# Eight-core decoder layer pair: two weight loads of the self attention issued from ScalarE's queue instead of SyncE's

## The chip, the cores and the metric

The kernel runs on the 8 cores of one Trainium2 chip, each with its own four of 32 sequences and all of the weights. Nothing passes between the cores. The time is that of the device, in microseconds, of the slowest core; times with a core's number beside them come from the profile of one execution.

## The reference

x (32, 64, 256) goes through two layers one after the other; ctx (32, 64, 256) is the context of the cross attentions. With all biases, scales and masks left out:

```python
# layer 0: 16 heads of 16
q, k, v = split(layernorm(x) @ w_qkv)                  # self attention, masked
x = x + attention(q, k, v) @ w_ao
q, (k, v) = layernorm(x) @ w_q, split(ctx @ w_kv)      # cross attention, masked
x = x + attention(q, k, v) @ w_co
x = x + gelu(layernorm(x) @ w1) @ w2
# layer 1: twice a cross attention with 16 heads of 128 and one bias key, then an MLP
for i in (1, 2):
    x = x + attention(layernorm(x) @ wq_i, ctx @ wk_i, ctx @ wv_i) @ wo_i
x = x + gelu(layernorm(x) @ w_fc1) @ w_fc2
```

## The kernel before

**Units and pieces.** The weights stand in DRAM as a row of units (w_units), each [128, 1024] fp32, 512 KB; those of self.k and self.q fill half of one, 256 KB. self.vo holds the value and the output weights of the self attention, cross.kv and cross.qo the four of layer 0's cross attention, kv.0 to kv.15 and qo.0 to qo.15 those of layer 1 by pairs of heads, w1 and w2 those of the MLPs. A unit is loaded into one of 5 buffers named stage. ScalarE then writes ring_hi, the unit rounded to fp32r (the steps called hi), and GpSimd, for some units VectorE, writes ring_lo, what the rounding lost (the steps called lo). TensorE multiplies in three parts, hi x hi, hi x lo and lo x hi (three_halves, L242). kv.0 alone is used plain from stage (L876). The pair ring_hi and ring_lo lies in one of 9 slots.

**Order.** What each engine does, and in which order, stands in a table written by hand (ORDER, one text for each of SP, PE, ACT, DVE, POOL); a loop on each engine goes through its text and calls step. Every step waits on semaphores for just what it reads and for the space that it writes. An engine works in order, so that what stands behind a waiting step waits too; this holds for SP, which issues every load: a load waits until its stage buffer is free, and then the transfer runs by itself on the core's 16 DMA engines.

**Numbers of units.** UNITS is the list of the loads in their order on SP. The number n of a unit in it decides three things: its row in DRAM, its stage buffer n % 5 (free when ring_lo of unit n - 5 is written, or, for kv.0, after its last use) and its ring slot n % 9 (hi waits for the last use of unit n - 9):

```python
UNITS = [st[1:] for st in named("SP", "load")]
...
before = UNITS[n - STAGES]
if before in PLAIN:
    wait_used(sp, before)
else:
    lo_wait(sp, before)
```

**The first 40 us.** SP issues x, a mask, self.k, the small vectors, self.q, self.vo, bv_raw, kv.0, the context c, kv.1. VectorE and GpSimd make the statistics of x (rstd.0 by pow on GpSimd) and z; TensorE runs warming multiplications (warm) and turns z into hT (turn.0). Q0.1.p and K0.1.p are the projections of the self attention, S0, E0, T0, O0 its scores, exponentials, transposes and sums over v, ctx0 and out0.1 its output; K.g and V.g are keys and values of layer 1, put between them on TensorE. On GpSimd follow, after lo.self.q: mask.1, bv (a difference of two bias rows, which SP stores to a scratch in DRAM in 16 copies, bv_store, and loads again as bv_rel, once it has landed), lo.self.vo, bias_keys, lo.c, lo.kv.1, then x_bias, which adds the first output bias to x and waits for the transfer rows.1 (384 KB), then lo.kv.2 and lo.cross.kv. TensorE's step K0.2.0 waits for this last one. The turn of self attention's output into the next norm (add.0, turn.1) comes behind it.

The lines of the profile: 437 the load of x, 442 small, 445 masks, 448 rows, 458 the units, 463 and 474 bv_store and bv_rel; 543 hi, 492 lo on GpSimd, 502 bv, 514 x_bias; 580 T0 on ScalarE, 583 its ctx0.

Of the kernel before, what the change touches and what calls it, by code (L numbers as in the profile page):

```python
# [22 lines left out]
ACT = mybir.ActivationFunctionType  # L23
# [9 lines left out]
KD = D // P  # L33
# [11 lines left out]
DMA = 16  # L45
# [22 lines left out]
for _name, _n in (  # L68
# [22 lines left out]
"SP": """  # L91
    x masks.1 load.self.k small.0 load.self.q load.self.vo bv_raw load.kv.0 c load.kv.1 bv_store rows.0 small.1 load.cross.kv bv_rel.0 load.kv.2
    rows.1 bv_rel.1 load.kv.3 masks.2 load.kv.5 load.kv.4 bv_rel.2 load.cross.qo bv_rel.4 load.kv.6 load.kv.7 bv_rel.5 load.kv.8 bv_rel.3 load.w2.0.0
# [15 lines left out]
"ACT": """  # L109
    hi.self.k hi.self.q turn.0 Q0.1.0 Q0.1.1 hi.self.vo hi.c K.0 hi.kv.1 E0.1.0 T0.1.0 hi.cross.kv E0.1.1 hi.kv.2 T0.1.1 E0.1.2 K.1 T0.1.2 ctx0.1.0  # L110
    E0.1.3 T0.1.3 hi.kv.3 ctx0.1.1 hi.kv.4 hi.kv.5 hi.cross.qo K.2 K.3 turn.1 hi.kv.6 Q0.2.0 Q0.2.1 K.4 E0.2.0 hi.kv.7 K.5 T0.2.0 E0.2.1 T0.2.1 E0.2.2
# [37 lines left out]

UNITS = [st[1:] for st in named("SP", "load")]  # L150
LO_BY_DVE = {st[1:] for st in named("DVE", "lo")}
# [95 lines left out]
def build(nc, dram, out):  # L247
    with ExitStack() as ctx:
# [175 lines left out]
        def with_zero_key(st):  # L424

            return s_bank(st)[:, 0:B * KEYS].rearrange("p (b n) -> p b n", n=KEYS)

        block = ctx.enter_context(nc.Block(name="layers"))

        @block.sync  # L430
        def _(sp):
            yv = out.rearrange("(t p) d -> p t d", p=P)

            def step(st):
# [3 lines left out]
                elif kind == "c":  # L438
                    sp.dma_start(c_raw[:, :, :], dram["cT"].rearrange("p (k t) -> p k t", k=KD)).then_inc(c_loaded, DMA)
                elif kind == "small":  # L440
# [8 lines left out]
                elif kind == "load":  # L449
                    n = UNITS.index(key)  # L450
                    if n >= STAGES:
# [4 lines left out]
                        else:  # L456
                            lo_wait(sp, before)
                    sp.dma_start(stage[n % STAGES][:, 0:WIDTHS[key]], dram["w_units"][n, :, 0:WIDTHS[key]]).then_inc(unit_loaded[n % STAGES], DMA)
                elif kind == "bv_raw":
                    sp.dma_start(bv_raw[:, :, :], dram["bv_xv"]).then_inc(bv_loaded, DMA)  # L460
                elif kind == "bv_store":
                    sp.wait_ge(set_up_by_pool.sem, set_up_by_pool.after(("bv",)))
                    sp.dma_start(dram["bv_scratch"].rearrange("c (h n) -> h c n", n=HD1), bv_raw[:, 0, :].unsqueeze(1).to_broadcast([LAYERS * NH, COPIES, HD1]))\
                        .then_inc(bv_stored, DMA)
                elif kind == "bv_rel":
                    chunk = key[0]
                    if chunk == 0:
                        sp.wait_ge(bv_stored, DMA)
                    if chunk >= BV_SLOTS:

                        before = [("V", (chunk - BV_SLOTS) * BV_CHUNK + i) for i in range(BV_CHUNK)]
                        sp.wait_ge(dve_took.sem, max(dve_took.after(st) for st in before))
                    n = BV_CHUNK * 2 * HD1
                    sp.dma_start(bv_rel[chunk % BV_SLOTS][:, :],
                                 dram["bv_scratch"][:, chunk * n:(chunk + 1) * n].unsqueeze(1).to_broadcast([COPIES, P // COPIES, n]))\
                        .then_inc(bv_rel_loaded[chunk % BV_SLOTS], DMA)
                elif kind == "y":
                    sp.wait_ge(x_added.sem, x_added.after((5, key[0])))
                    sp.dma_start(yv[:, key[0], :], x[:, key[0], :]).then_inc(y_stored, DMA)
# [50 lines left out]
        def _(act):  # L530
            def step(st):
                kind, key = st[0], st[1:]
                if kind == "hi":
                    hi, lo, whole = pieces(key)
# [643 lines left out]
```

## Time and profile before

| what | value |
|---|---|
| time, median of 3 runs | 210.56 us (210.37 to 211.5) |
| profiled execution | 210.2 us |
| span of its slowest core, core 1 | 208.4 us |
| spans of the 8 cores | 204.0 to 208.4 us |
| TensorE busy | 194.9 us, 93% of the span |
| VectorE, ScalarE, GpSimd busy | 137.4, 133.5, 105.1 us |
| moved by the DMA engines | 27.91 MB, mean 134 GB/s |
| loads of units of 512 KB | 43, median 5.0 us from issue to landing |

The span is the time from a core's first instruction to its last in the profiled execution; that execution's own time is 1.8 us longer. Busy shares are means over the whole span; the first 40 us, which this case is about, look different from the rest. The chain of waits follows the work that ended last back to its releasers; a transfer in it is counted from its issue to its landing.

### The profile page before, as it was taken

Reading aid. Unit: us, or ns where it says so; the run is one execution under the profiler, and the core shown is the slowest. Engines: PE = TensorE matmul, PEld = TensorE weight load, DVE = VectorE, ACT = ScalarE, POOL = GpSimd, SP = SyncE. Lnnn points to the kernel's source line nnn. Section 1 sums busy time; section 2 is a strip of 40 time slices with the busy share of each in tenths; the row PEclk is TensorE's granted clock in tenths of the full one; section 3 lists DMA queues with packets and bytes.
Section 4 is the critical chain, followed back from the end, with each engine's and each line's share of the span. In section 5 each row is a group of like instructions: output and inputs, shape, how many; then the busy total and the mean of one; then the engine's idle time right before and its main releaser. Section 6 shows DMA issues by size and latency. Waiting matters only on the chain.

```text
span 208.4 us, 4484 instructions; the slowest of 8 cores (204.0 to 208.4 us)
## 1 busy us (share of the span) xinstructions
PE 194.9 (93%) x1766; PEld 183.3 (88%) x1766; DVE 137.4 (66%) x309; ACT 133.5 (64%) x263; POOL 105.1 (50%) x65
## 2 busy tenths in 40 slices
PE   7699988999978899999999999999999999989894
PEld 7597868989777889988999999998999999979894
DVE  2579984778873988884855647359474656637781
ACT  2455662775778189547687978778467896761830
POOL 3318387196716937378035491387903448005820
PEclk9999996999999999999999999999999999999999
DMA  5988995801775174686301305963634120300001
GB/s 101 304 216 184 254 287 157 234 2 54 218 250 189 49 241 166 252 148 186 126 3 53 153 0 187 301 166 112 197 104 152 57 96 2 104 0 0 3 2 50
DMA packets 9813, 27.91 MB, mean 134 GB/s; under 512 B 1184, under 2 KB 2496, under 8 KB 9792
## 3 DMA queue, kind: packets, MB, share of 16 engines
q1 hardware_dynamic: 9792, 27.62, 45.5%
q8 instruction: 14, 0.23, 0.4%
q14 instruction: 7, 0.06, 0.1%
HBM read 27.09 MB, written 0.52 MB: 133 GB/s over the span
## 4 chain that ended last, share of the span: by engine, by line
PE 74%; DMA 9%; DVE 5%; POOL 4%; ACT 3%; SPq 1%; issue 1%; DVEq 0%; ACTq 0%
PE fill L242 42%; PE acc L242 14%; PE C L1044 7%; DMA rows_sb<-in_rows 5%; PE S L1023 4%; POOL ring_lo L492 3%; DMA stage<-in_w_units 3%; PE PT L1033 2%; DMA bv_scratch<-bv_raw 2%; PE PT L908 1%; PE S L949 1%; DVE ring_lo L662 1%; DVE v L766 1%; ACT kT_early L593 1%; PE PT L959 1%
## 5 line engine op out<-in xcount | busy, mean ns | idle before, releaser
L492 POOL TENSOR_TENSOR ring_lo<-stage,ring_hi 128x1024 fp32r<-128x1024 f32 (+1 forms) x38 | 91.6, 2425 | 61.6 <-ACT ring_hi L543 61.5
L543 ACT ACTIVATE ring_hi<-stage 128x1024 fp32r<-128x1024 f32 (+1 forms) x44 | 45.0, 1040 | 10.5 <-DMA stage<-in_w_units 9.7
L242 PE MATMUL fill<-hT_hi,ring_hi 128*128 128x256 f32 x108 | 31.8, 299 | 1.0 <-DVE hT_lo L686 0.6
L242 PE MATMUL fill<-hT_hi,ring_lo 128*128 128x256 f32 x108 | 30.0, 282 | 0.0
L242 PE MATMUL fill<-hT_lo,ring_hi 128*128 128x256 f32 x108 | 28.5, 282 | 0.0
L790 DVE SCALAR_TENSOR_TENSOR ctxT_lo<-C,small_sb,ctxT_hi 128x256 fp32r<-128x256 f32 x32 | 14.0, 478 | 17.8 <-ACT ctxT_hi L614 17.8
L242 PEld LDWEIGHTS fill<-hT_hi,ring_hi 128*128 128x128 f32 x108 | 20.5, 190 | 2.2 <-DVE hT_lo L686 0.9
L499 POOL TENSOR_TENSOR rstd<-mv,power 128x1 f32<-128x1 f32 x12 | 6.6, 554 | 27.7 <-DVE mv L646 27.5
L242 PEld LDWEIGHTS fill<-hT_hi,ring_lo 128*128 128x128 f32 x108 | 20.6, 191 | 0.0
L242 PE MATMUL fill<-c_hi,ring_hi 128*128 128x256 f32 x64 | 19.3, 302 | 1.1 <-DVE v L766 0.6
L242 PEld LDWEIGHTS fill<-hT_lo,ring_hi 128*128 128x128 f32 x108 | 19.8, 191 | 0.0
L593 ACT ACTIVATE kT_early<-fill,bk_rel 128x256 f32<-128x256 f32 x28 | 11.7, 472 | 11.8 <-PE fill L242 9.5
L242 PE MATMUL fill<-ring_hi,c_hi 128*128 128x256 f32 x64 | 19.0, 297 | 0.1
L242 PE MATMUL fill<-c_hi,ring_lo 128*128 128x256 f32 x64 | 18.6, 291 | 0.0
L242 PE MATMUL fill<-c_lo,ring_hi 128*128 128x256 f32 x64 | 18.6, 291 | 0.0
L242 PE MATMUL fill<-ring_lo,c_hi 128*128 128x256 f32 x64 | 18.2, 284 | 0.0
L242 PE MATMUL fill<-ring_hi,c_lo 128*128 128x256 f32 x64 | 18.2, 284 | 0.0
L1044 PE MATMUL C<-blocks,v 128*128 128x128 f32 x128 | 16.9, 275 | 1.0 <-DVE ctxT_lo L790 1.0
L614 ACT ACTIVATE ctxT_hi<-C,small_sb 128x256 fp32r<-128x256 f32 x32 | 13.4, 472 | 5.8 <-PE C L1044 5.5
L1044 PEld LDWEIGHTS C<-blocks,v 128*128 128x128 f32 x128 | 15.6, 191 | 1.2 <-ACT blocks L608 1.2
L595 ACT ACTIVATE q<-fill,small_sb 128x256 f32<-128x256 f32 x32 | 13.4, 471 | 4.8 <-PE fill L242 4.7
L608 ACT ACTIVATE blocks<-PT 64x256 f32<-64x256 f32 x32 | 12.1, 378 | 6.2 <-PE PT L1033 5.7
(130 smaller groups left out, 497.1 us busy)
## 6 DMA issues: line engine op xcount, KB each, us to landing
stage<-in_w_units SPq DMA_DIRECT2D x43, 512.0 KB, 5.0
bv_rel<-bv_scratch SPq DMA_DIRECT2D x8, 256.0 KB, 6.7
stage<-in_w_units SPq DMA_DIRECT2D x2, 256.0 KB, 5.5
rows_sb<-in_rows SPq DMA_DIRECT2D x1, 512.0 KB, 6.5
rows_sb<-in_rows SPq DMA_DIRECT2D x1, 384.0 KB, 10.5
x_sb<-in_x SPq DMA_DIRECT2D x1, 256.0 KB, 3.4
c_raw<-in_cT SPq DMA_DIRECT2D x1, 256.0 KB, 8.4
bv_scratch<-bv_raw SPq DMA_DIRECT2D x1, 256.0 KB, 3.4
```

The costliest lines, as they stand in the source:

```text
L242: done = pe.matmul(out, weights(a, part), moving(b, part), start=(first and n == 0), stop=(last and n == len(products) - 1))
L492: pool.tensor_tensor(lo, whole, hi.bitcast(F32), ALU.subtract).then_inc(unit_lo[False].sem, 1)
L499: pool.tensor_tensor(rstd[:, t:t + 1], mv[:, t, 1:2], power[:, t:t + 1], ALU.pow).then_inc(rstd_done.sem, 1)
L543: act.activation(hi, whole, ACT.Copy).then_inc(unit_hi.sem, 1)
L593: last = act.activation(dst[:, odd, :, 0:SEQ], by_seq(src), ACT.Identity, bias=bk_rel[:, 2 * g + odd:2 * g + odd + 1])
L595: last = act.activation(dst[:, odd, :], src, ACT.Identity, bias=col("bq1", 2 * g + odd))
L608: last = act.activation(blocks[g % 2][part, :, :, part].rearrange("p e t q -> p t e q"), pt[part, :, :, :], ACT.Copy)
L614: act.activation(ctxT[g % CTX_SLOTS][0][:, odd, :], C[:, odd * T:(odd + 1) * T], ACT.Identity, bias=col("xv1", 2 * g + odd)).then_inc(ctx_ ...
L790: dve.scalar_tensor_tensor(ctxT[g % CTX_SLOTS][1][:, odd, :], C[:, odd * T:(odd + 1) * T], col("xv1", 2 * g + odd), ctxT[g % CTX_SLOTS][0] ...
L1023: last = pe.matmul(s_bank(st)[odd * SEQ:(odd + 1) * SEQ, b * KEYS:(b + 1) * KEYS], q[g % Q_SLOTS][:, odd, tok], kT[g % KV_SLOTS][:, odd, b ...
L1033: last = pe.transpose(PT[:, first:first + P], probs[g % 2][:, t * P:(t + 1) * P], const("ident"))
L1044: last = pe.matmul(C[:, first:first + P], v[g % KV_SLOTS][:, t, odd * HD1:(odd + 1) * HD1], blocks[g % 2][:, odd, t, :], start=True, stop= ...
```

## The change

ScalarE's text begins with load.self.k and load.self.vo, which are gone from SP's. UNITS now takes the loads of ScalarE first, so the numbers of self.q and self.vo are swapped: self.vo is 1, self.q is 2, all others keep theirs. The rest of the change makes helpers of two issues (load_unit, load_context) and ties the wait for the stored bv to the first bv_rel of the text, which is bv_rel.0 as before.

```diff
--- before.py
+++ after.py
@@ -89,7 +89,7 @@
 
 ORDER = {
 "SP": """
-    x masks.1 load.self.k small.0 load.self.q load.self.vo bv_raw load.kv.0 c load.kv.1 bv_store rows.0 small.1 load.cross.kv bv_rel.0 load.kv.2
+    x masks.1 small.0 load.self.q bv_raw load.kv.0 c load.kv.1 bv_store rows.0 small.1 load.cross.kv bv_rel.0 load.kv.2
     rows.1 bv_rel.1 load.kv.3 masks.2 load.kv.5 load.kv.4 bv_rel.2 load.cross.qo bv_rel.4 load.kv.6 load.kv.7 bv_rel.5 load.kv.8 bv_rel.3 load.w2.0.0
     load.w1.0.0 load.w1.0.1 rows.2 load.w2.0.1 load.kv.9 load.qo.0 load.kv.10 load.qo.1 load.kv.11 load.qo.2 load.qo.5 load.qo.3 bv_rel.6 load.kv.12
     load.qo.4 load.qo.6 load.qo.7 load.kv.13 load.kv.14 load.qo.8 load.qo.9 load.kv.15 load.qo.10 bv_rel.7 load.qo.12 load.qo.11 load.qo.13
@@ -107,7 +107,7 @@
     out.15.1 warm.12 turn.5 warm.5 up.1.0 up.1.1 up.1.2 down.1.0.1 up.1.3 down.1.0.0 down.1.1.0 down.1.2.0 down.1.1.1 down.1.2.1 down.1.3.0 down.1.3.1
 """,
 "ACT": """
-    hi.self.k hi.self.q turn.0 Q0.1.0 Q0.1.1 hi.self.vo hi.c K.0 hi.kv.1 E0.1.0 T0.1.0 hi.cross.kv E0.1.1 hi.kv.2 T0.1.1 E0.1.2 K.1 T0.1.2 ctx0.1.0
+    load.self.k load.self.vo hi.self.k hi.self.q turn.0 Q0.1.0 Q0.1.1 hi.self.vo hi.c K.0 hi.kv.1 E0.1.0 T0.1.0 hi.cross.kv E0.1.1 hi.kv.2 T0.1.1 E0.1.2 K.1 T0.1.2 ctx0.1.0
     E0.1.3 T0.1.3 hi.kv.3 ctx0.1.1 hi.kv.4 hi.kv.5 hi.cross.qo K.2 K.3 turn.1 hi.kv.6 Q0.2.0 Q0.2.1 K.4 E0.2.0 hi.kv.7 K.5 T0.2.0 E0.2.1 T0.2.1 E0.2.2
     hi.kv.8 T0.2.2 E0.2.3 hi.w1.0.1 T0.2.3 hi.w1.0.0 ctx0.2.0 K.6 hi.w2.0.0 ctx0.2.1 K.7 K.8 turn.2 hi.kv.9 hi.w2.0.1 up.0.0 hi.kv.10 up.0.1 hi.qo.0
     up.0.2 up.0.3 hi.qo.2 hi.qo.1 K.9 hi.kv.11 turn.3 hi.qo.3 K.10 Q.0 Q.1 S.0 S.1 K.11 T.0 Q.2 PV.0 hi.qo.4 S.2 T.1 Q.3 hi.qo.5 PV.1 T.2 S.3 Q.4 PV.2
@@ -147,7 +147,7 @@
     return [st for st in STEPS[engine] if st[0] in kinds]
 
 
-UNITS = [st[1:] for st in named("SP", "load")]
+UNITS = [st[1:] for st in named("ACT", "load") + named("SP", "load")]
 LO_BY_DVE = {st[1:] for st in named("DVE", "lo")}
 WIDTHS = {u: UNIT // 2 if u in (("self", "k"), ("self", "q")) else UNIT for u in UNITS}
 
@@ -425,6 +425,15 @@
 
             return s_bank(st)[:, 0:B * KEYS].rearrange("p (b n) -> p b n", n=KEYS)
 
+        def load_context(engine):
+
+            engine.dma_start(c_raw[:, :, :], dram["cT"].rearrange("p (k t) -> p k t", k=KD)).then_inc(c_loaded, DMA)
+
+        def load_unit(engine, u):
+
+            n = UNITS.index(u)
+            engine.dma_start(stage[n % STAGES][:, 0:WIDTHS[u]], dram["w_units"][n, :, 0:WIDTHS[u]]).then_inc(unit_loaded[n % STAGES], DMA)
+
         block = ctx.enter_context(nc.Block(name="layers"))
 
         @block.sync
@@ -436,7 +445,7 @@
                 if kind == "x":
                     sp.dma_start(x[:, :, :], dram["x"].rearrange("p (t d) -> p t d", t=NT)).then_inc(x_loaded, DMA)
                 elif kind == "c":
-                    sp.dma_start(c_raw[:, :, :], dram["cT"].rearrange("p (k t) -> p k t", k=KD)).then_inc(c_loaded, DMA)
+                    load_context(sp)
                 elif kind == "small":
                     part = (slice(0, EARLY_SMALL), slice(EARLY_SMALL, n_small))[key[0]]
                     sp.dma_start(small[:, part], dram["small"][:, part]).then_inc((small_loaded, late_small_loaded)[key[0]], DMA)
@@ -455,7 +464,7 @@
                             wait_used(sp, before)
                         else:
                             lo_wait(sp, before)
-                    sp.dma_start(stage[n % STAGES][:, 0:WIDTHS[key]], dram["w_units"][n, :, 0:WIDTHS[key]]).then_inc(unit_loaded[n % STAGES], DMA)
+                    load_unit(sp, key)
                 elif kind == "bv_raw":
                     sp.dma_start(bv_raw[:, :, :], dram["bv_xv"]).then_inc(bv_loaded, DMA)
                 elif kind == "bv_store":
@@ -464,7 +473,7 @@
                         .then_inc(bv_stored, DMA)
                 elif kind == "bv_rel":
                     chunk = key[0]
-                    if chunk == 0:
+                    if st == named("SP", "bv_rel")[0]:
                         sp.wait_ge(bv_stored, DMA)
                     if chunk >= BV_SLOTS:
 
@@ -530,7 +539,13 @@
         def _(act):
             def step(st):
                 kind, key = st[0], st[1:]
-                if kind == "hi":
+                if kind == "load":
+
+                    assert UNITS.index(key) < STAGES
+                    load_unit(act, key)
+                elif kind == "c":
+                    load_context(act)
+                elif kind == "hi":
                     hi, lo, whole = pieces(key)
                     if key == ("c",):
                         act.wait_ge(c_loaded, DMA)
```

On ScalarE, at its start, before (ring_0 is self.k, ring_1 self.q, ring_2 self.vo, by their numbers):

```order
L529 UNCONDITIONAL_BRANCH [waits barrier_Pool_Activation_PE_DVE_SP_release]
L543 ACT_TABLE_LOAD
L543 ACTIVATE ring_0_hi<-stage_0 128x512 [waits unit_0_loaded]
L543 ACTIVATE ring_1_hi<-stage_1 128x512 [waits unit_1_loaded]
L553 ACTIVATE hT_hi<-fill_0,small_sb 128x256 [waits fill_full,small_loaded]
L553 ACTIVATE hT_hi<-fill_1,small_sb 128x256 [waits h_done,fill_full]
...
L543 ACTIVATE ring_2_hi<-stage_2 128x1024 [waits unit_2_loaded]
```

and with the change:

```order
L538 UNCONDITIONAL_BRANCH [waits barrier_Pool_Activation_PE_DVE_SP_release]
L435 DMA stage_0<-in_w_units 128x512
L435 DMA stage_1<-in_w_units 128x1024
L558 ACT_TABLE_LOAD
L558 ACTIVATE ring_0_hi<-stage_0 128x512 [waits unit_0_loaded]
L558 ACTIVATE ring_2_hi<-stage_2 128x512 [waits unit_2_loaded]
L568 ACTIVATE hT_hi<-fill_0,small_sb 128x256 [waits fill_full,small_loaded]
L568 ACTIVATE hT_hi<-fill_1,small_sb 128x256 [waits h_done,fill_full]
...
L558 ACTIVATE ring_1_hi<-stage_1 128x1024 [waits unit_1_loaded]
```

Two issues stand ahead of the table load; the work behind them has the same order, with the slots 1 and 2 swapped.

On SP, from the row behind the store of bv to kv.3, before (stage_0 is loaded with cross.kv, stage_1 with kv.2, stage_2 with kv.3):

```order
L448 DMA rows_sb<-in_rows 128x256
L442 DMA small_sb<-in_small 128x164
L458 DMA stage_0<-in_w_units 128x1024 [waits unit_lo_by_dve]
L474 DMA bv_rel_0<-bv_scratch 128x1x512 [waits bv_stored]
L458 DMA stage_1<-in_w_units 128x1024 [waits unit_lo_by_pool]
L448 DMA rows_sb<-in_rows 128x768
L474 DMA bv_rel_1<-bv_scratch 128x1x512
L458 DMA stage_2<-in_w_units 128x1024 [waits unit_lo_by_pool]
```

and with the change:

```order
L457 DMA rows_sb<-in_rows 128x256
L451 DMA small_sb<-in_small 128x164
L435 DMA stage_0<-in_w_units 128x1024 [waits unit_lo_by_dve]
L483 DMA bv_rel_0<-bv_scratch 128x1x512 [waits bv_stored]
L435 DMA stage_1<-in_w_units 128x1024 [waits unit_lo_by_pool]
L457 DMA rows_sb<-in_rows 128x768
L483 DMA bv_rel_1<-bv_scratch 128x1x512
L435 DMA stage_2<-in_w_units 128x1024 [waits unit_lo_by_pool]
```

The order is the same. The semaphore that kv.2's load into stage_1 waits for is the same one too, unit_lo_by_pool, but the buffer held self.q before and holds self.vo now, so the value waited for is that of lo.self.vo, two of GpSimd's signals later in the program (mask.1 and bv lie between); kv.3's load into stage_2 now waits for lo.self.q.

## Rows read from the trace of the kernel before

**Rows 1.** Spans and mean granted TensorE clock of the cores.
```profile
core 0: 206.1 us, clock 1.000
core 1: 208.4 us, clock 0.992
...
core 3: 207.5 us, clock 1.000
...
core 7: 204.0 us, clock 0.999
```

**Rows 2.** Chain of waits, core 0: start, length (us), what, count.
```profile
2.59 6.91 DMA stage<-in_w_units
...
33.47 3.07 PE fill L242 x24
```

**Rows 3.** Chain of waits, core 7.
```profile
2.59 5.09 DMA stage<-in_w_units
...
31.58 3.07 PE fill L242 x24
```

**Rows 4.** Chain of waits, core 1.
```profile
2.12 0.43 SPq L442
...
2.59 5.83 DMA stage<-in_w_units
...
16.20 10.49 DMA rows_sb<-in_rows
...
28.04 4.66 POOL ring_lo L492 x2
...
32.84 4.59 PE fill L242 x24
```

**Rows 5.** Windows, core 1: busy by engine, granted clock, DMA share, GB/s.
```profile
0.00:2.00 2.00, 0.95 (x4) 0.95 (x5) 0.20 (x4) 1.27 (x1) 1.39 (x6) 1.00 0.05 5
0.00:8.41 8.41, 5.91 (x32) 5.72 (x33) 2.91 (x12) 1.91 (x2) 2.46 (x8) 1.00 0.73 174
4.00:5.00 1.00, 1.00 (x6) 1.00 (x6) 0.81 (x3) 0.00 (x0) 0.04 (x1) 1.00 0.46 94
7.00:8.00 1.00, 0.25 (x2) 0.25 (x3) 0.45 (x1) 0.52 (x1) 0.00 (x0) 1.00 1.10 349
18.00:20.00 2.00, 1.83 (x14) 1.83 (x15) 1.93 (x4) 1.67 (x3) 1.49 (x3) 1.00 1.01 173
30.00:36.00 6.00, 4.48 (x35) 4.16 (x36) 2.96 (x8) 1.80 (x3) 5.01 (x3) 0.73 0.56 159
```

**Rows 6.** Timeline, core 1: start, length (us), engine, line, [idle before, releaser].
```profile
6.89 0.63 ACT L543 ACTIVATE ring_hi<-stage 128x512 fp32r<-128x512 f32 x1 [4.88 <-DMA stage<-in_w_units]
...
7.75 0.55 PE L917 MATMUL fill<-small_sb,z 128*128 128x128 f32 x3 [1.44 <-DMA small_sb<-in_small]
...
15.59 0.56 SPq L458 DMA_DIRECT2D stage<-in_w_units  x1
...
15.67 2.36 POOL L492 TENSOR_TENSOR ring_lo<-stage,ring_hi 128x1024 fp32r<-128x1024 f32 x1 [4.22 <-ACT ring_hi L543]
...
23.96 1.06 ACT L543 ACTIVATE ring_hi<-stage 128x1024 fp32r<-128x1024 f32 x1
...
25.56 0.60 ACT L580 ACTIVATE probsT<-PT 128x512 f32<-128x512 f32 x1 [0.55 <-PE PT L959]
...
37.96 2.94 ACT L543 ACTIVATE ring_hi<-stage 128x1024 fp32r<-128x1024 f32 x3
```

**Rows 7.** Transfers, core 1, issued at 3.1, 14.9, 15.6: KB, us to landing.
```profile
stage<-in_w_units SPq DMA_DIRECT2D x1, 512.0 KB, 7.0
...
bv_rel<-bv_scratch SPq DMA_DIRECT2D x1, 256.0 KB, 7.2
...
stage<-in_w_units SPq DMA_DIRECT2D x1, 512.0 KB, 8.3
```

**Rows 8.** Timeline of GpSimd, core 0.
```profile
27.76 4.72 POOL L492 TENSOR_TENSOR ring_lo<-stage,ring_hi 128x1024 fp32r<-128x1024 f32 x2
```

## Prediction

> **What bounds the kernel now.** I read the spans of the cores first, then the chain of waits of three cores up to 60 us, then the windows of the first 36 us, and last the single transfers with their landing times. The spans [rows 1] run from 204.0 to 208.4 us; core 1 ends last and is the only one of them with a granted clock visibly under 1. The profiled execution took 210.2 us, so 1.8 us lie around the span; the three timed runs have a median of 210.56, 0.36 us above it. Below, the sum is made against 210.2 and the 0.36 is added at the end.
>
> The change touches only the first 40 us, so the question is when each core gets through its start. Two chains compete there, and both end at the same instruction: the first matmul of K0.2.0, the cross attention's key projection, which waits for ring_lo of load.cross.kv.
> - Chain A, cores 0 and 7. The q unit is the last of the early data: it is issued at 2.59 and lands 6.91 us later on core 0, 5.09 us later on core 7 [rows 2, 3]. From there the chain is engine work without one transfer: ring_hi on ScalarE, ring_lo on GpSimd, 24 matmuls, the evacuations of Q0 on ScalarE, ring_hi and ring_lo of the value and output unit, then TensorE nearly without a break until K0.2.0 starts at 33.47 (core 0) and 31.58 (core 7). The distance from q's landing is 33.47 - 9.50 = 23.97 and 31.58 - 7.68 = 23.90: a constant.
> - Chain B, core 1. The rows transfer (rows.1) is issued at 16.20 and lands at 26.69; x_bias on GpSimd waits for it, and behind x_bias stand ring_lo of kv.2 and of cross.kv (4.66 us), so K0.2.0 starts at 32.84 [rows 4]. Chain A would have allowed 8.42 + 23.9 = 32.3; so B costs this core 0.5 us.
>
> Behind that instruction the cores do the same work: 206.1 - 33.47 = 172.6 us on core 0, 204.0 - 31.58 = 172.4 on core 7, but 208.4 - 32.84 = 175.6 on core 1. The difference of 3 us is not data: from 30 to 36 us TensorE was busy 4.48 of 6 us there and its granted clock was 0.73 on average, against 1.00 in every other window [rows 5]. It stood at its lower level, 1.2 instead of 2.4 GHz, for (1 - 0.73) x 2 x 6 = 3.2 us, and what follows a fall waits for it. The half clock is what makes core 1 the slowest.
>
> **The change, part by part.**
> 1. *SP issues two transfers fewer ahead of q.* One issue takes 0.43 us plus 0.04: small's goes out at 2.12, q's at 2.59 [rows 4]. In the changed kernel q goes out at 2.12, small where k was, k at about 0.75 and vo at about 1.2 on ScalarE (vo before at 2.59 + 0.47 = 3.06). What covers ScalarE's two issues (2 x 0.45 = 0.9 us): its first ring_hi starts at 6.89, after 4.88 us of idleness that the landing of k ends [rows 6]. Cost nothing; without that cover the 0.9 us would stand in front of chain A.
> 2. *vo comes ahead of q in the transfers.* Ahead of and with q stood x 256, masks 32, k 256, small 73 and q 256 KB, 873 KB. With vo beside them it is 1,385 KB (1,418 kB). Bounds for q's landing: at the mean rate up to it, 174 GB/s, the extra 512 KB (524 kB) take 3.0 us, less 0.47 for the earlier issue: +2.5. At the 349 GB/s that the engines reach at 7 to 8 us, all 1,418 kB take 4.1 us; next to nothing moves before 2 us (5 GB/s), so it can land at 6.1 at the earliest: -2.3 [rows 5]. I take -0.4, the issue time alone. The row nearest to it is the window that ends with q's landing: 8.41 us x 174 GB/s = 1,463 kB had moved by then, more than the 1,418 kB that will lie ahead of q. vo was thus nearly through as well; the 94 GB/s and the share of 0.46 at 4 to 5 us show engines that are not full while k, small and q are on their way; and what sets q's landing is the last of 16 engines and not the sum of bytes. The Trainium skill, "DMA: Bandwidth & Descriptors", section "Issuing engines are not separate DMA queues", says that starting transfers from several engines at once saves only the sequencer's time for starting them; by that the term would be -0.47 at most as well, and no run here shows it yet.
> 3. *x, small and k.* k now flows beside x, at most all of its 256 KB ahead of it: 0.75 us at 349 GB/s. TensorE's first transposes, the first use of x's statistics there, start at 7.75 and wait 1.44 us for small, not for z [rows 6]. Cost nothing; without small as cover it would be up to 0.75. small itself goes out 0.47 earlier.
> 4. *vo's earlier landing gives nothing.* It landed at 3.06 + 7.0 = 10.1 [rows 7]. Its ring_lo starts at 15.67, when GpSimd has waited 4.22 us for ring_hi [rows 6], and ring_hi, some 1 us long, stands behind Q0.1.1 in ScalarE's order: it started about 4.5 us after the landing.
> 5. *The slots of stage swap, and kv.2 gets a new wait.* The unit numbers come from the order of the loads, now ScalarE's first: vo is number 1 and q number 2. kv.2 (number 6) reuses slot 1. Before it waited for ring_lo of q, long done, and was issued at 15.59 [rows 6], right behind bv_rel.0. Now it waits for ring_lo of vo, which GpSimd ends at 18.03 [rows 6], so it goes out at 18.06: 2.45 us later. Behind it on SP stand rows.1 and bv_rel.1, then kv.3, which waited for just this ring_lo before and now has three issues more in front of it (3 x 0.47 = 1.4 us). rows.1 is on chain B. Bounds: 0, if the transfers queued in front keep the engines busy meanwhile, and +2.45, if its landing follows its issue. Nearest row: the DMA share is 1.01 at 18 to 20 us [rows 5], and bv_rel.0, ahead of kv.2 in both, lands 7.2 us after an issue right before kv.2's [rows 7], so at about 22, 4 us after the new issue of kv.2. The queue does not run dry; only engines that were through early with bv_rel.0 lose something. I take +0.4 on chain B.
> 6. *kv.2 itself* landed at 15.59 + 8.3 = 23.9 [rows 7]; ScalarE took it at 23.96 and idled 0.55 us before the next evacuation, T0.1.1 [rows 6]. A landing up to 0.6 later is free; beyond that chain A moves too, with T0.1.1, E0.1.2 and K.1 queued behind it on ScalarE.
> 7. *Ring slots.* hi.cross.qo (number 10) now waits for the last use of vo, out0.1, instead of q's. out0.1 is 12 matmuls, half of a row of 24 with 3.07 us [rows 2], so 1.5 us, and starts when the context before it is evacuated; the ring_hi in question is the last of three with 2.94 us together [rows 6], so it starts 1.96 us after that evacuation. Slack about 0.4, cost 0. If it failed, K.2's evacuation stands behind it. kv.6 now waits for q's last use, earlier than before.
>
> Sum: core 1, on chain B: the store of bv, which SP's later transfers stand behind, waits for GpSimd behind ring_lo of q and so follows q, so -0.4, then +0.4: 0. Core 0, on chain A: -0.4, since chain B has 0.9 us to spare on core 0 (ring_lo of cross.kv ends at 27.76 + 4.72 = 32.48 [rows 8], K0.2.0 starts at 33.47). The slowest core keeps its place: 210.2 + 0 = 210.2, and with the 0.36 of the median 210.5 us. Its own range: -1.0 to +1.0.
>
> **The rivals.**
> - *Slower I: the wait for ring_lo of vo.* If rows.1's landing follows its issue by more than the transfers in front cover, chain B decides on every core: on core 0 from 0.9 us more, on core 1 at once. With +1.5 to +2.45 on B and -0.4 for q core 1 gets +1.1 to +2.0: 211.7 to 212.6 us. For it: the chain of core 1 goes through this transfer, and the idle time of TensorE grows where core 1 already lost its clock, so a second core may pay the 3 us: core 3 would go from 207.5 to 210 or so and give 212.4. Against: the full queue at 18 to 20 us [rows 5]. Chance 0.18.
> - *Slower II: vo's bytes are served ahead of q's.* On each DMA engine the 48 KB of k and vo (768 KB in 16) then pass before q's 16 KB. q lands later by 1.0 to 2.5 us; from q on everything is constant, so 211.5 to 213.0. It decides as soon as q lands later: core 0 has nothing to spare on chain A, core 1 has 0.5 us. For it: the mean of 174 GB/s up to 8.41 is half of what follows. Against: 1,463 kB had moved by then. The Trainium skill, same page, section "Queues, rings and completion order", says that each DMA engine alternates between the queues it has work for; by that the short queue of ScalarE is through while SP's masks and small pass, which is this rival. Chance 0.10.
> - *Faster: the slow stretch is waiting, and two queues overlap it.* The 94 GB/s at 4 to 5 us is filled by k and vo, q lands 1 to 2.3 us earlier, the bv_store with it. Core 1 gains about 1 us by chain A, less on B, and where the gaps of TensorE shrink it keeps its clock; then core 3 (207.5 before) ends last with 1 less: 206.5 + 1.8 + 0.36 = 208.7. Range 207.5 to 209.4. Against: rows.1 comes after the same bytes as before, so chain B caps the gain: on core 0 at 0.9 us. Chance 0.27.
> - *Nothing of it acts*, as part of the forecast: k and vo were never what was waited for.
>
> **How the numbers follow.** Forecast 0.45 for a change within 0.5% (1.05 us, about what a measurement of this kernel can tell from no change), 0.27 for the faster rival, 0.28 for the two slower ones. The range goes from 208.7, the middle of the faster rival, to 212.3, inside both slower ones: about 0.1 is left out on either side.
>
> **What would show it.** In the changed kernel: q's landing on each core against 7.68, 8.42 and 9.50 on cores 7, 1 and 0 (step 2; the distance to K0.2.0 must stay 23.9 where chain A holds); the DMA share and rate of 3 to 6 us; SP's issue of kv.2 at the end of ring_lo of vo; the landing of rows.1 against 26.7 and whether x_bias waits for it (step 5); ScalarE's wait ahead of ring_hi of kv.2 (step 6) and of cross.qo (step 7); the granted clock at 32 to 36 us. I am wrong if q's landing moves by over 1 us either way, or rows.1 lands over 1 us later relative to q.

## The result and the profile after

The changed kernel took 212.19 us (median of 6 runs) beside 210.47 us for the kernel before (6 runs): a ratio of 1.0085, with a 95% interval of 1.0052 to 1.0117. It is slower by about 1.7 us. Runs in which a whole die was disturbed, which come with every kernel, are left out of all ratios (here one of the six of the change, 233.16 us), and of one experiment too few remained for a ratio. The profiled execution took 212.23 us, with these spans and granted clocks:

```profile
core 0: 208.7 us, clock 0.990
core 1: 206.3 us, clock 0.992
...
core 3: 209.4 us, clock 0.992
core 4: 210.4 us, clock 0.984
...
core 7: 210.4 us, clock 0.982
```

In [rows 1] core 7 was the quickest core with 204.0 us; now it ends last, together with core 4, and no core has its full clock any more. Core 1, slowest before, has gained 2.1 us. But which core ends last differs from one execution to the next: in five executions of the change it was core 4, 2, 6, 5 and 3 in turn. So neither a core's gain nor its loss between two single executions is the worth of the change. The mean of the eight spans is steadier; it rises from 206.1 to 208.4 us here. Core 7 is followed below because its loss can be told apart step by step.

The two chains of the prediction meet at K0.2.0 as before. The chain of waits of core 0 (start, length, what):

```profile
1.66 8.37 DMA small_sb<-in_small
...
10.07 1.07 PE fill L932 x4
11.14 2.78 PE PT L923 x14
...
18.87 2.38 POOL ring_lo L501
...
35.52 3.07 PE fill L242 x24
```

In [rows 2] the q unit heads this chain; here it is small, the table that the first transposes need, issued 0.46 us earlier (1.66 against 2.12) and landing 8.37 us later instead of 5.6. K0.2.0 starts at 35.52 instead of 33.47, and behind it almost nothing has changed: 208.7 - 35.52 = 173.2 us against 172.6. The rows "PE PT L923 x14" are filler matmuls (warm.7) that keep TensorE busy between the transposes and Q0. They were off the chain before. The chain of core 7:

```profile
1.65 8.72 DMA small_sb<-in_small
...
10.42 1.11 PE fill L932 x4
11.53 2.99 PE PT L923 x14
14.52 3.19 PE fill L242 x24
...
19.78 2.37 POOL ring_lo L501
...
22.16 0.34 SPq L435
...
22.54 8.85 DMA rows_sb<-in_rows
...
31.47 1.30 POOL x_sb L523
32.77 4.64 POOL ring_lo L501 x2
...
37.55 3.10 PE fill L242 x24
```

Here everything adds up: K0.2.0 goes from 31.58 [rows 3] to 37.55, by 5.97 us. ring_lo of q starts 3.28 us later (11.69 against 8.41). From it to ring_lo of vo it was 6.5 us on every core before (core 1: 15.67 [rows 6] less 9.14); now it is 19.78 - 11.69 = 8.09 us, 1.6 more. And ring_lo of vo ends at 22.15, from where core 0 needs 35.52 - 21.25 = 14.27 us to K0.2.0, which would be 36.4; it is 37.55, because SP issues kv.2 only at 22.16 and rows.1 behind it (chain B), 1.1 more. 3.3 + 1.6 + 1.1 = 6.0.

The 1.6 us are the clock. Windows of core 7 (window, its length, busy by engine, granted clock, DMA share, GB/s):

```profile
6.00:8.00 2.00, 0.02 (x1) 0.00 (x0) 1.12 (x4) 0.63 (x1) 0.54 (x2) 1.00 0.97 262
8.00:10.00 2.00, 0.00 (x0) 0.00 (x0) 1.42 (x3) 0.01 (x1) 0.53 (x2) 0.56 0.96 326
10.00:12.00 2.00, 1.58 (x8) 1.59 (x9) 0.53 (x2) 1.01 (x2) 0.31 (x1) 0.50 1.00 355
12.00:14.00 2.00, 2.00 (x11) 2.00 (x11) 1.49 (x4) 0.64 (x2) 1.84 (x3) 0.50 0.37 151
14.00:16.00 2.00, 2.00 (x15) 2.00 (x15) 0.00 (x0) 0.37 (x1) 0.00 (x1) 0.73 0.55 96
...
22.00:24.00 2.00, 1.72 (x13) 1.73 (x14) 1.93 (x4) 1.56 (x3) 1.60 (x3) 1.00 0.01 2
```

TensorE was busy for 0.02 us from 6 to 10 us, since its first fillers were through and small had not landed; before, it was busy for 1.89 of 2 us from 6 to 8 and 1.00 of 2 from 8 to 10 on this core. The same windows of the kernel before:

```profile
6.00:8.00 2.00, 1.89 (x17) 1.70 (x16) 1.20 (x3) 0.30 (x1) 0.00 (x0) 1.00 0.97 356
8.00:10.00 2.00, 1.00 (x9) 0.81 (x8) 1.07 (x3) 1.24 (x3) 1.51 (x2) 1.00 1.04 339
```

In the changed kernel the granted clock then fell to 0.50, its lower level of 1.2 GHz, for (1 - 0.56) x 2 x 2 + 2 + 2 + (1 - 0.73) x 2 x 2 = 6.8 us. At the full clock the transposes and the filler behind them took 2.22 us on core 0 before; by an estimate from that they would have ended at 10.42 + 2.22 = 12.64 on core 7, before ring_lo of q ends (12.96), and would have cost nothing. From 6 to 14 us the mean clock was 0.64 on core 7, 0.79 on six other cores, 0.95 on core 2, where it fell only in the matmuls of Q0 (24 in 4.54 us; 3.15 on core 0 before), and 1.00 on none; before it was 1.00 on all. Last row of core 7's table above: at 22 to 24 us the DMA engines had nothing to do (share 0.01), while kv.2 had just been issued.

What delayed the data shows in ScalarE's and VectorE's first rows of core 0 (start, length, engine, line, and in brackets the idle time before it and what ended that):

```profile
0.74 0.90 ACTq L435 DMA_DIRECT2D stage<-in_w_units  x2
...
7.05 0.43 DVE L657 BATCH_NORM_STATS2 stats<-x_sb 128x6 f32<-128x256 f32 x1 [6.01 <-DMA x_sb<-in_x]
7.21 0.63 ACT L558 ACTIVATE ring_hi<-stage 128x512 fp32r<-128x512 f32 x1 [4.26 <-DMA stage<-in_w_units]
...
10.07 1.07 PE L932 MATMUL fill<-small_sb,z 128*128 128x128 f32 x4 [3.15 <-DMA small_sb<-in_small]
...
11.47 1.27 POOL L501 TENSOR_TENSOR ring_lo<-stage,ring_hi 128x512 fp32r<-128x512 f32 x1 [2.55 <-ACT ring_hi L558]
```

x is issued at 0.74 in both kernels. In the mean of the eight cores small landed at 7.5 us before and lands at 9.3 now. The statistics of x, its first use, started at 3.42 to 4.15 us on the eight cores before (mean 3.7) and start at 4.71 to 7.05 now (mean 6.1). ring_lo of q started at 8.41 to 10.51 before (mean 9.35) and starts at 10.00 to 11.69 now (mean 10.84): 1.5 us later, although q was issued 0.47 earlier. The second queue is in the page's list of queues as q10:

```profile
q1 hardware_dynamic: 9504, 26.84, 40.5%
q10 hardware_dynamic: 288, 0.79, 1.7%
```

Its 0.79 MB are k and vo and nothing else.

### The profile page after: what moved, and what is told of

It is laid out like the page before. It is cut to its first block, busy times and chain, and to the rows that moved or that the text cites. A ratio compares the mean times of both kernels' runs of the same rounds, so it can differ in the third digit from the quotient of the medians.

```text
span 210.4 us, 4484 instructions; the slowest of 8 cores (206.3 to 210.4 us)
## 1 busy us (share of the span) xinstructions
PE 195.0 (93%) x1766; PEld 183.6 (87%) x1766; DVE 137.2 (65%) x309; ACT 134.0 (64%) x263; POOL 105.0 (50%) x65
## 4 chain that ended last, share of the span: by engine, by line
PE 76%; DMA 8%; DVE 5%; POOL 4%; ACT 3%; issue 1%; SPq 1%; DVEq 0%
PE fill L242 43%; PE acc L242 13%; PE C L1059 7%; PE S L1038 4%; DMA rows_sb<-in_rows 4%; DMA small_sb<-in_small 4%; POOL ring_lo L501 3%; PE PT L923 3%; PE PT L1048 2%; PE S L964 1%; DVE ring_lo L677 1%; DVE v L781 1%; ACT kT_early L608 1%; PE fill L932 1%; PE PT L974 1%
## 5 line engine op out<-in xcount | busy, mean ns | idle before, releaser
L242 PE MATMUL fill<-c_hi,ring_hi 128*128 128x256 f32 x64 | 18.7, 293 | 1.7 <-POOL ring_lo L501 1.1
L242 PE MATMUL fill<-c_hi,ring_lo 128*128 128x256 f32 x64 | 18.1, 282 | 0.0
L242 PE MATMUL fill<-c_lo,ring_hi 128*128 128x256 f32 x64 | 18.1, 282 | 0.0
L1059 PEld LDWEIGHTS C<-blocks,v 128*128 128x128 f32 x128 | 15.6, 191 | 1.2 <-ACT blocks L623 1.2
```

Of the source, the lines that this page charges most:

```text
L242: done = pe.matmul(out, weights(a, part), moving(b, part), start=(first and n == 0), stop=(last and n == len(products) - 1))
L1059: last = pe.matmul(C[:, first:first + P], v[g % KV_SLOTS][:, t, odd * HD1:(odd + 1) * HD1], blocks[g % 2][:, odd, t, :], start=True, stop= ...
```

## The experiments

Ratios are against the kernel before on the same chip, with 95% intervals. Loads issued in another order keep their unit numbers where the edit says so (`UNITS[0:3] = k, q, vo`), so that the slots of stage are those of the kernel before.

**The change itself, again** (e10_change_again).

> The change itself once more, beside the runs of before that the next three kernels are compared with: +0.5% to +1.2%.

Measured: 1.0094 [1.0056, 1.0132]. Statistics of x at 5.4 to 7.2 us, ring_lo of q at 10.0 to 11.6 us. The result stands.

**The two parts of the change apart** (e1_swap_only and e2_queue_only). The first is the kernel before, with vo and q only exchanging their numbers; the second is the change, with the numbers put back.

```
 e1_swap_only (before)
 UNITS = [st[1:] for st in named("SP", "load")]
+UNITS[0:3] = [("self", "k"), ("self", "vo"), ("self", "q")]

 e2_queue_only (change)
 UNITS = [st[1:] for st in named("ACT", "load") + named("SP", "load")]
+UNITS[0:3] = [("self", "k"), ("self", "q"), ("self", "vo")]
```

> All loads stay on SP in the order of before; only the unit numbers of self.q and self.vo are swapped, so kv.2 waits for ring_lo of vo. Theory A (the loss is the early data, whose bytes now share the DMA engines with vo): small lands at 6.4 to 8.6 us as before, ring_lo of kv.2's predecessor delays kv.2 by 2.4 us, rows.1 lands 0 to 1 us later; time against before within 0.3%. Rival B (the loss is the new wait of kv.2): the whole of the change's loss, +0.6% to +1.0%, is here, with rows.1 landing over 1 us later and x_bias waiting for it on most cores.

> ScalarE issues k and vo as in the change, but the numbers stay those of before (q 1, vo 2), so kv.2 waits for ring_lo of q. Theory A: most of the loss is here, +0.5% to +0.9%; x lands at 6 to 7 us, small at 8.6 to 10.4, TensorE idles over 2 us before the transposes and its clock is at half at some point from 8 to 13 us on most cores. Rival B: no loss, within 0.2% of before.

Measured: 1.0015 [0.998, 1.005] for the exchange, 1.0106 [1.0071, 1.0141] for the queue. The intervals don't touch: the loss comes with the queue, and the exchange alone costs 0.5% at the most. That the wait for ring_lo of vo is real and can still be covered is seen in the timeline of GpSimd, core 7 of e1_swap_only:

```profile
14.83 2.36 POOL L493 TENSOR_TENSOR ring_lo<-stage,ring_hi 128x1024 fp32r<-128x1024 f32 x1 [4.22 <-ACT ring_hi L544]
...
25.06 1.28 POOL L515 TENSOR_TENSOR x_sb<-x_sb,rows_sb 128x512 f32<-128x512 f32 x1 [3.35 <-DMA rows_sb<-in_rows]
26.29 4.70 POOL L493 TENSOR_TENSOR ring_lo<-stage,ring_hi 128x1024 fp32r<-128x1024 f32 x2
```

and of SP's queue, same core and kernel:

```profile
14.43 0.63 SPq L475 DMA_DIRECT2D bv_rel<-bv_scratch  x1
17.21 0.34 SPq L459 DMA_DIRECT2D stage<-in_w_units  x1
17.60 0.43 SPq L449 DMA_DIRECT2D rows_sb<-in_rows  x1
```

SP stands from 15.1 to 17.2 us, until the row of GpSimd at 14.83 ends. rows.1 lands at 25.0, the two ring_lo behind it end at 30.99, and K0.2.0 starts at 31.48 on this core: 0.5 us to spare, and the same time as before (31.58). Not every core has this cover. Chain of waits of core 0 of the same execution:

```profile
18.88 8.80 DMA rows_sb<-in_rows
...
33.81 4.55 PE fill L243 x24
```

ring_lo of vo ended at 18.48 there. With the 14.27 us of chain A K0.2.0 could have started at 32.75; behind rows.1 it started at 33.81, 1.1 us later, and this core ended last. Step 5 of the prediction is thus seen at work on one core of this execution, but over all runs it stays below what the ratio can tell.

In e2_queue_only, on the other hand, the beginning is the one of the changed kernel. Timeline, core 1:

```profile
5.89 0.43 DVE L658 BATCH_NORM_STATS2 stats<-x_sb 128x6 f32<-128x256 f32 x1 [4.86 <-DMA x_sb<-in_x]
...
9.74 1.12 PE L933 MATMUL fill<-small_sb,z 128*128 128x128 f32 x4 [3.41 <-DMA small_sb<-in_small]
...
10.96 1.26 POOL L502 TENSOR_TENSOR ring_lo<-stage,ring_hi 128x512 fp32r<-128x512 f32 x1 [3.19 <-ACT ring_hi L559]
```

**Which of the two units does it** (e3_k_only, e9_vo_behind_k). Both keep the numbers. In the first ScalarE issues k alone and SP issues vo behind q; in the second ScalarE issues vo too, but behind its ring_hi of k.

```
 e3_k_only (e2_queue_only)
-    x masks.1 small.0 load.self.q bv_raw load.kv.0 c
+    x masks.1 small.0 load.self.q load.self.vo bv_raw load.kv.0 c
-    load.self.k load.self.vo hi.self.k
+    load.self.k hi.self.k

 e9_vo_behind_k (e2_queue_only)
-    load.self.k load.self.vo hi.self.k
+    load.self.k hi.self.k load.self.vo
```

> ScalarE issues only k (256 KB), vo goes out on SP behind q, the numbers stay. Theory A (what counts is how many bytes share the engines with x and small): x has 256 KB beside it instead of 768, small lands near 7 to 8 us, no later than before, q too; within 0.3% of before. A rival (a second queue is slow by itself, whatever it carries): x lands as late as in the change, over 5.5 us, and the time is +0.5% or more.

> As e2_queue_only, but ScalarE issues vo only behind ring_hi of k, at 5 to 7 us, so that x, small and most of q have only k beside them, and ring_hi of k does not stand behind a wait as it did in e5_vo_late. Theory A: as e3_k_only, small lands at 5.5 to 8.6 us; time within 0.3% of before. Rival (k in a second queue with x is what costs): as e2_queue_only, +1%.

Measured: 1.0024 [0.9993, 1.0056] and 0.9989 [0.9931, 1.0048]. Both lie below the whole interval of e2_queue_only, from which e9_vo_behind_k differs in the issue time of one transfer, vo. Timeline of core 1 of e9_vo_behind_k, against the same core above:

```profile
4.59 0.43 DVE L658 BATCH_NORM_STATS2 stats<-x_sb 128x6 f32<-128x256 f32 x1 [3.56 <-DMA x_sb<-in_x]
...
4.78 0.33 ACTq L436 DMA_DIRECT2D stage<-in_w_units  x1
...
6.54 0.87 PE L933 MATMUL fill<-small_sb,z 128*128 128x128 f32 x4 [0.32 <-DMA small_sb<-in_small]
...
7.25 1.73 PE L924 MATMUL PT<-warm 128*128 128x128 f32 x14
...
7.75 1.27 POOL L502 TENSOR_TENSOR ring_lo<-stage,ring_hi 128x512 fp32r<-128x512 f32 x1 [1.29 <-ACT ring_hi L559]
```

vo leaves at 4.78 instead of about 1.2 us, and ring_lo of q starts 3.2 us earlier; TensorE waits 0.32 us instead of 3.41 and the filler row takes 1.73 us. Over the cores ring_lo of q starts at 7.1 to 9.7 us (mean 8.3, a microsecond before the kernel before), and the clock from 6 to 14 us is 1.00 on six cores, 0.79 on two. With k alone (e3_k_only) ring_lo of q starts at 8.9 us in the mean. So the early issue of vo is the cause, and k alone in the second queue costs 0.6% at the most. small shows how it acts: in the mean of the cores it lands at 9.6 us in e2_queue_only, at 6.8 with k alone and at 6.7 with vo behind k.

x behaves differently. Its statistics start at 5.5 us in the mean in both (4.5 to 7.0 in e3_k_only), against 3.7 before and 6.1 in the changed kernel: most of its delay comes with k already. That did not make these two kernels slower, but it takes back what q gained. In e9_vo_behind_k the chain up to ring_lo of vo goes through x and no longer through q on cores 0, 2, 5, 6 and 7; ring_lo of vo follows that of q after 7.8 us in the mean instead of 6.5 and starts at 16.1 us, no earlier than in the kernel before (15.9).

**vo on ScalarE, behind a wait for small** (e5_vo_late).

```
 e5_vo_late (e2_queue_only)
+                    if key == ("self", "vo"):
+                        act.wait_ge(small_loaded, DMA)
                     load_unit(act, key)
```

> As e2_queue_only, but ScalarE waits for small's landing before it issues vo. Theory A: with vo's 512 KB out of the way x and small land as in e3_k_only, q at 7.5 to 8.5 us, ahead of before; vo lands at 10 to 12 us, still before its ring_hi; time between -0.5% and +0.1% of before. If the second queue as such were the cause: as e2_queue_only.

Measured: 1.0053 [1.0025, 1.008], a miss. In the mean small came as wanted (6.5 us), ring_lo of q did not (9.5 us): ScalarE's table load of 1.28 us and its ring_hi of k stand behind the wait. ring_hi of k starts at 7.3 to 10.1 us, with ring_hi of q, VectorE's ring_lo of k and hT_lo behind it, and from ring_lo of q to that of vo it took 7.65 us or more on seven cores instead of 6.5. The experiment made a wait of its own; e9_vo_behind_k asks the same question without it.

**The clock** (e6_warm, e12_before_warm). 22 instead of 13 pairs of filler matmuls ahead of the transposes, in the changed kernel and, as a control, in the one before.

```
-    warm.13 turn.0
+    warm.22 turn.0
```

> The change with 22 instead of 13 of the warming multiplications ahead of the transposes (9 more, on a buffer that nobody reads), so TensorE is busy to about 8.5 us. Theory: besides the later data, the change pays for TensorE's idle 2.6 to 4.4 us before the transposes: the clock falls to half, and the 7 warming multiplications behind the transposes (14 rows, 2.9 to 3.2 us instead of 1.7) end after ring_lo of q and so hold Q0 back by about 1 us. Expected: the granted clock stays 1.00 at 6 to 14 us on most cores, Q0 starts right behind ring_lo of q, time +0.1% to +0.5% against before (the change: +0.85%). Rival (the clock costs nothing here, the data alone does): +0.8% or more.

> The kernel before with 22 instead of 13 warming multiplications ahead of the transposes: the control for e6_warm. Before, TensorE idles 0 to 3 us there and keeps its clock, so they have nothing to give: within 0.2% of before, at most 0.3% slower where small lands ahead of their end. If e6's gain had nothing to do with the change, this one gains 0.3% or more as well.

Measured: 1.0037 [0.9995, 1.0079] and 0.9994 [0.9941, 1.0047]. Windows of core 7 of e6_warm:

```profile
6.00:8.00 2.00, 2.00 (x19) 2.00 (x19) 1.53 (x5) 0.63 (x1) 1.01 (x2) 1.00 1.07 305
8.00:10.00 2.00, 2.00 (x19) 1.82 (x18) 1.62 (x4) 0.68 (x2) 0.06 (x1) 1.00 0.95 338
10.00:12.00 2.00, 1.57 (x14) 1.38 (x13) 1.32 (x4) 0.86 (x2) 1.81 (x3) 1.00 0.72 227
```

TensorE is busy where it idled in the changed kernel, and the clock stays at 2.4 GHz, here and on five other cores. On those six ring_lo of vo starts 6.5 us after that of q again (core 7: 10.02 to 16.56), while ring_lo of q is as late as in the changed kernel (mean 10.7). The kernel before, whose clock was 1.00 on all cores in that stretch, gains nothing from the same filler. The best value for the clock's share is the 0.5% between 1.0037 and 1.0085 or 1.0094; the intervals overlap, so the time does not prove this share. What the traces show is the mechanism: with the gap filled the clock stays up and the 6.5 us come back.

**Less filler, or more, behind the transposes** (e11_less_filler, e13_small_and_filler). Since the 14 rows of warm.7 are on the chain of the changed kernel, e11_less_filler cuts them to 6 there.

```
 e11_less_filler (change)
-    turn.0 warm.7 Q0
+    turn.0 warm.3 Q0
```

> The change with 3 instead of 7 warming multiplications behind the transposes. Theory: where the clock has fallen the 7 are the last thing that Q0 waits for; with 3 they end ahead of ring_lo of q and Q0 starts with it, 0.8 to 1.2 us earlier on the cores with half a clock, though Q0's own matmuls then run longer at half the clock. Time 0.2% to 0.4% under e10. If they only look late and the clock they keep up is worth more: equal to e10 or slower.

Measured: 1.0147 [1.0043, 1.025], where the change had 1.0094 [1.0056, 1.0132]. The expected gain did not come; the intervals overlap, so that it is slower than the change is not shown by the time. Windows of TensorE alone (window, length, busy, granted clock, DMA share, GB/s), core 3 of e11_less_filler:

```profile
12.00:14.00 2.00, 1.77 (x8) 0.50 0.50 201
14.00:16.00 2.00, 2.00 (x12) 0.55 0.54 95
...
36.00:40.00 4.00, 4.00 (x24) 0.57 1.01 241
```

and core 3 of e10_change_again, which has the full filler:

```profile
12.00:14.00 2.00, 2.00 (x13) 0.61 0.45 181
14.00:16.00 2.00, 2.00 (x19) 1.00 0.57 100
...
36.00:40.00 4.00, 4.00 (x36) 1.00 0.99 274
```

Less filler leaves TensorE short pauses (1.77 of 2 us), and the half clock lasts 2 us longer, into the matmuls of Q0: 12 matmuls instead of 19 in the same 2 us. It also falls a second time at 36 us here (in this kernel on four cores, in e10_change_again on one). What the shorter filler saves, the clock takes back in these traces.

In e8_small_on_act ScalarE issues small and a mask instead of weights and SP all weights (the branch that issues them is copied from SP's to ScalarE's steps). In e13_small_and_filler the filler behind the transposes is nearly doubled too:

```
 e8_small_on_act (change)
-    x masks.1 small.0 load.self.q bv_raw load.kv.0 c
+    x load.self.k load.self.q load.self.vo bv_raw load.kv.0 c
-    load.self.k load.self.vo hi.self.k
+    small.0 masks.1 hi.self.k

 e13_small_and_filler (e8_small_on_act)
-    turn.0 warm.7 Q0
+    turn.0 warm.13 Q0
```

> ScalarE issues small and the first mask (105 KB together), SP the rest in the order x, k, q, vo. Only little stands beside x, and small no longer waits behind k: small lands at 4 to 5 us instead of 6.4 to 8.6, x no later than 4.5, q is issued 0.9 us earlier and lands 0.3 to 0.9 us earlier; no idle of TensorE over 1 us before the transposes. Time -0.5% to 0%; chain B (rows.1) keeps the gain small.

> e8_small_on_act with 13 instead of 7 warming multiplications behind the transposes, since they start at 6 to 7 us there and TensorE then idles until ring_lo of q at 8.5 to 11 us, with the clock down on five of eight cores (0.80 to 0.87 over 6 to 14 us). Expected: clock 1.00 at 6 to 14 us, time -0.3% to -0.7% against before, below e8. If q's landing on the slowest core alone decides: as e8, within 0.3% of before.

Measured: 0.9997 [0.9945, 1.0049] and 0.9983 [0.9951, 1.0015]. With only 105 KB in the second queue x is hardly delayed: in e8_small_on_act its statistics start at 4.2 us in the mean instead of 3.7, and the transposes at 5.9 to 6.8 us, over a microsecond before those of the kernel before. But q is not there any sooner (ring_lo of q at 7.3 to 10.0 us), so TensorE idles behind the transposes instead of ahead of them and four cores (not five, as the expectation above has it) have a clock of 0.80 to 0.87 from 6 to 14 us. The longer filler brings it back to 0.95 and more on all cores, and the time still does not move by what a measurement can tell: the expected 0.3 to 0.7% did not come.

**k and q on ScalarE** (e7_kq_on_act).

```
 e7_kq_on_act (e2_queue_only)
-    x masks.1 small.0 load.self.q bv_raw load.kv.0 c
+    x masks.1 small.0 load.self.vo bv_raw load.kv.0 c
-    load.self.k load.self.vo hi.self.k
+    load.self.k load.self.q hi.self.k
```

> ScalarE issues k and q (256 KB each), vo goes out on SP behind small; numbers as before. If the order of bytes decides, q and small are both ahead of vo: q lands at 6.5 to 7.5 us, 1 to 2 us earlier than before; x, with 512 KB beside it, lands at 5.5 to 6.5 and z becomes what the transposes wait for, near 8 us. Time -0.5% to +0.3%. If the presence of a second queue with 500 KB and more in it is harmful whatever its order: +0.5% or more.

Measured: one time that can be used, 209.78 us, below the 210.67 us of the kernel before beside it, and so no ratio. The trace is of another execution, of 213.66 us. It has x at 5.9 to 7.5 us, the transposes at 8.2 to 10 us and stretches at the half clock on seven cores, as late as with k and vo. Whether 512 KB of k and q in the second queue cost time stays open; the single time does not say so.

## Why the prediction was wrong

It gave 210.5 us, within 0.5%, and the kernel is slower by 0.85%; 212.2 lies near the upper end of the range (212.3), and inside the 211.5 to 213.0 of the rival Slower II, to which it gave 0.10. Of that rival one half was right (vo's bytes pass before q, and q is later) and the other not: from q on not everything was constant, small and the clock came in.

- **Step 2 failed (vo ahead of q, taken at -0.4).** q's ring_lo starts 1.5 us later in the mean of the cores, 3.3 on core 7, where its landing at 2.11 + 8.8 = 10.9 is later than even the upper bound of +2.5 allows. The argument was that 1,463 kB had moved by 8.41, more than the 1,418 kB ahead of q. It took the bytes of all transfers for the bytes that q waits for. The same row could have warned: only 873 KB (894 kB) stood ahead of and with q then, so 569 kB of later transfers had moved before q was complete. In the changed kernel core 0 had moved 1.77 MB by 10.0 us (its windows of 2 to 10 us) and q was still not there. The engines did have room at 4 to 5 us, and it was filled (share on core 0 from 0.53 to 0.89), but there was too little of it: by 6 us a core had moved 0.81 MB in the mean instead of 0.67, 0.14 more, and vo is 0.52. x, the mask, small and q all came later. The bound from the mean rate (+2.5) was nearer than the value taken. The Trainium skill, "DMA: Bandwidth & Descriptors", section "Queues, rings and completion order", says that each DMA engine alternates between the queues for which it has work. The trace agrees in the direction: x, alone in front before, lands after 6.3 instead of 3.0 us on core 0. But the two queues did not share by bytes: on all eight cores the 768 KB of ScalarE's queue had landed before the 361 KB of x, the mask and small in SP's (vo at 9.4 and small at 10.0 us on core 0, 8.9 and 9.3 in the mean). Sharing by packets would fit, as k and vo are only 288 packets together (q10 above); no run here tests it.
- **Step 3 failed (x, small and k cost nothing).** x came 0.9 to 3.3 us later, not 0.75 at most; k alone beside it makes 1.8 us of the 2.4 in the mean (e3_k_only). And its cover, small, moved too: 8.4 us from issue to landing instead of 5.6 on core 0. The 1.44 us that TensorE waited for small on core 1 [rows 6] became 2.63 there, 1.72 became 3.15 on core 0, and on core 7, where it had not waited, it was 4.40. As small heads the chain of six of the eight cores, this step is where most of the delay went through. What stood as the cover was itself in the queue that the change delays.
- **The clock** was priced at 30 to 36 us only. It fell near the transposes on seven cores and in Q0's matmuls on core 2. Between ring_lo of q and that of vo this cost 0.5 us (core 6: 7.06 instead of 6.5) to 1.6 us (core 7).
- **Step 5 (kv.2's new wait, +0.4 on chain B)**: the wait is there as described, SP issues kv.2 when ring_lo of vo ends. Alone it costs nothing measurable (e1_swap_only), though 1.1 us on core 0 of its profiled execution. In the changed kernel it decides on cores 2, 4 and 7, by 0.2, 0.9 and 1.1 us; the reason given, that the queue does not run dry, does not hold on core 7 (share 0.01 at 22 to 24 us). e2_queue_only without this wait is as slow, so it was not what the time hung on.
- **Steps 1, 4, 6 and 7 held.** SP issued q at 2.12; ScalarE's issues (0.90 us) lie in its idle time, of which 4.26 us are left; nobody waits for vo's landing; kv.2 comes in time for ScalarE, which idles 0.55 us before the next evacuation, T0.1.1, as before (0.54 on core 7); ring_hi of cross.qo costs nothing. The 0.47 us of issue time were saved. By the Trainium skill, "DMA: Bandwidth & Descriptors", section "Issuing engines are not separate DMA queues", that saving is all there is to gain. The trace agrees, and adds a loss of 1.5 us on q.
- **The slowest core did not keep its place.** The sum was built on core 1, which gained 2.1 us; as said above, the last core changes from one execution to the next, and the prediction had one execution.
- **The constants held**: 173.2 us behind K0.2.0 against 172.6, 14.27 us from ring_lo of vo to it, 23.9 from q's landing where the clock stayed up and chain A decides (e6_warm, core 3: ring_hi of q at 10.59, K0.2.0 at 34.48).
- **The faster rival**: e9_vo_behind_k has q a microsecond earlier and is still no faster than can be measured (0.9989, which leaves room for 0.7%): the later x takes the microsecond back.

How the 1.7 us split into data and clock is not known to better than about 1 us. Why x is late with k alone beside it, by 1.8 us where k's bytes take 0.75, stays open; a part of it is a later start. By 2.5 us a core had moved 0.10 MB in the mean in the kernel before (0.12 in e1_swap_only), and only 0.04 to 0.08 MB in every kernel that uses the second queue, even with small and a mask alone in it. No version beat the kernel before.

## What to carry to other kernels

A second DMA queue brought little bandwidth here (1.36 instead of 1.24 MB moved by 8 us, in the mean of the cores) and was a second claim on it. So never issue at once, beside urgent transfers, a large one that nobody waits for yet: issued behind ScalarE's first ring_hi, vo did no measurable harm. Nothing put into the second queue in these runs made the kernel measurably faster either. When a stall is costed as covered by a wait for another transfer, look in which queue that one is: if the change delays both, it is no cover. And near a gap of TensorE ask what the clock does behind it; do not count a filler on the chain as a saving before its removal has been measured.

## What the runs showed of the hardware

- With 768 KB issued at 0.74 and 1.2 us in a second queue small (73 KB), in the first, took 8.4 instead of 5.6 us from issue to landing on core 0 and 8.7 instead of 4.3 on core 7. With the larger 512 KB issued at 4.8 us small landed at 6.7 us in the mean (7.5 before), and the time was 0.9989 [0.9931, 1.0048].
- On all eight cores of the changed kernel the second queue's 768 KB had landed before small, which ends the first 361 KB of the other queue (8.9 and 9.3 us in the mean).
- In every kernel that used two queues less had moved by 2.5 us, 0.04 to 0.08 MB per core instead of 0.10 to 0.12, even with 105 KB in the second.
- 4 us without work (core 7, 6 to 10 us) were followed by 6.8 us at 1.2 GHz. The 14 filler matmuls took 2.99 us in place of 1.73 and the four transposes ahead of them 1.11 where core 0 of the kernel before needed 0.66.
- With 8 of these 14 filler matmuls taken away the half clock lasted 2 us longer on core 3, into the matmuls of Q0, and the time was 1.0147 [1.0043, 1.025], no better than the 1.0094 [1.0056, 1.0132] of the change.
